# Routing weights as rows by DMA with a GpSimd multiply, two gate banks, and a listed order of two streams

## The edit

The weights of the experts are transposed once a chunk in fp32, written to a DRAM buffer and read back, for each pair, as two rows that the DMA spreads over 64 partitions each. GpSimd does the multiply with them, and the selection matmul, the bf16 split and VectorE's third multiply go. The gate matmuls write banks 0 and 2 in turn, and wait for the step before the last; the down matmul of a pair comes two steps later instead of one. The transposes move into turn 14 of the attention. The ring of expert weights has six places, with loads asked for two steps later. The two streams are merged by lists of run lengths (`t` token steps, `s` state steps) in place of costs.

```diff
-PER, RING = 1, 4
+PER, RING = 1, 6
+COMB_RING = 3
+COMB_TURN = 14
...
+MIDDLE = (
+    "8t 1s 4t 1s 2t 1s 4t 2s 1t 5s 1t 1s 2t 2s 1t 1s 1t 1s 2t 1s 1t 1s 1t 1s 4t 1s 2t 1s 2t 2s 1t 2s 1t "
+    "1s 1t 1s 1t 1s 1t 2s 5t 1s 3t 1s 1t 1s 2t 1s 1t 1s 1t 1s 2t 1s 1t 1s 1t 1s 3t 2s 1t 1s 1t 1s 1t 2s "
+    "1t 3s 1t 1s 1t 3s 3t 2s 5t 1s 3t 1s 2t 1s 1t 1s 1t 1s 1t 1s 1t 1s 1t 1s 1t 2s 1t 1s 1t 1s 1t 1s 1t "
+    "1s 1t 1s 1t 1s 2t 2s 1t 2s 1t 2s 1t 2s 1t 2s 2t 2s 1t 1s 4t 2s 1t 1s 3t 2s 2t 2s"
+)
...
+LAST = (
+    "9t 3s 1t 1s 3t 2s 1t 1s 1t 1s 2t 2s 2t 1s 1t 1s 1t 1s 2t 2s 2t 2s 2t 8s 1t 2s 1t 3s 1t 9s 1t 3s 1t "
+    "47s"
+)
...
-        comb_p = sb("comb_p", [P, TILES, 2, P // HALF_E, HALF_E], BF16)
-        combT = sb("combT", [P, 2, CHUNK], BF16)
+        combT = sb("combT", [E0, CHUNK])
+        comb_row = sb("comb_row", [P, COMB_RING, CHUNK])
...
-            tops = row(c, "rt_top", 5)
+            tops = row(c, "rt_top", 4)
             out = steps(c, "rt_logit")
             for n, step in enumerate(scores):
                 out.append(step)
                 if n % 3 == 2 and tops:
                     out.append(tops.pop(0))
-            return out + tops + steps(c, "o_turn moe o_T o_out rt_turn rt_T") + row(c, "moe", M)[1:]
+            return out + tops + steps(c, "o_turn moe o_T o_out") + row(c, "moe", M)[1:]
...
+        def merge(order, **streams):
+
+            out, taken = [], {name: 0 for name in streams}
+            for run in order.split():
+                name, count = run[-1], int(run[:-1])
+                out += streams[name][taken[name]:taken[name] + count]
+                taken[name] += count
+            assert all(taken[name] == len(streams[name]) for name in streams)
+            return out
 
         def merged(c):
             now, following = router(c), start0(c + 1)
             beside = now[:2] + following[:4] + now[2:4] + following[4:6] + now[4:6] + following[6:7] + now[6:] + following[7:]
-            tokens = end0(c) + beside + ffn_steps(c) + layer0(c + 1)
-            return merge(tokens, length(end0(c)), states(c))
+            return merge(MIDDLE, t=end0(c) + beside + ffn_steps(c) + layer0(c + 1), s=states(c))
 
         def last_chunk(c):
-            return merge(end0(c) + router(c) + ffn_steps(c), length(end0(c)), states(c), 1)
+            return merge(LAST, t=end0(c) + router(c) + ffn_steps(c), s=states(c))
...
+        def gate_bank(n):
+
+            return 2 if n % 2 else 0
...
+            def comb_load(c, pair):
+                if pair >= COMB_RING:
+                    sp.wait_ge(moe_h.sem, moe_h.at(c, pair - COMB_RING + 1))
+                for e in range(2):
+                    sp.dma_start(comb_row[e * INTER:(e + 1) * INTER, pair % COMB_RING, 0:N(c)],
+                                 t["comb_rows"][c, 2 * pair + e, 0:N(c)].partition_broadcast(INTER)).then_inc(comb_in[pair % COMB_RING].sem, 16)
+
+            def att(c, n):
+                if n == COMB_TURN + 1:
+                    sp.wait_ge(rt_ok.sem, rt_ok.at(c, 1))
+                    sp.dma_start(t["comb_rows"][c, :, 0:N(c)], combT[:, 0:N(c)]).then_inc(comb_stored.sem, 16)
+                if n == COMB_TURN + 2:
+                    sp.wait_ge(comb_stored.sem, comb_stored.at(c, 16))
+                    for pair in range(COMB_RING):
+                        comb_load(c, pair)
+
             def moe(c, n):
-                if n and n - 1 + RING < LOADS:
-                    experts(c, n - 1 + RING)
+                if n >= 2 and n - 2 + COMB_RING < PAIRS:
+                    comb_load(c, n - 2 + COMB_RING)
+                if n >= 3 and n - 3 + RING < LOADS:
+                    experts(c, n - 3 + RING)
...
+                elif n == COMB_TURN:
+                    rt_turn(c)
+                    pe.wait_ge(rt_ok.sem, rt_ok.at(c, 1))
...
-            def rt_turn(c, _):
+            def rt_turn(c):
                 pe.wait_ge(rt_v.sem, rt_v.at(c, rt_v.per(c)))
-                bank = pa[:, 2, :].bitcast(BF16)
-                for h in range(2):
-                    for k in range(T(c)):
-                        last = pe.transpose(bank[:, h * CHUNK + k * P:h * CHUNK + (k + 1) * P],
-                                            comb_p[:, k, h, :, :].rearrange("p a e -> p (a e)"), identb[:, :])
+                pe.wait_ge(pT_ok.sem, pT_ok.at(c, COMB_TURN))
+                for k in range(T(c)):
+                    last = pe.transpose(pa[0:E0, 2, k * P:(k + 1) * P], comb[:, k, :], ident[:, :])
                 last.then_inc(rt_ps.sem, 1)
...
                 pair = n - 1
-                pe.wait_ge(moe_s.sem, moe_s.at(c, n))
                 if pair % PER == 0:
                     load = pair // PER
                     arrived = w_in[load % RING]
                     pe.wait_ge(arrived.sem, arrived.at(c, 16 * (load // RING + 1)))
-                pe.matmul(pa[:, 0, 0:N(c)], expert(pair, 0), xT, start=True, stop=True).then_inc(moe_g.sem, 1)
+                pe.wait_ge(moe_s.sem, moe_s.at(c, n - 1))
+                pe.matmul(pa[:, gate_bank(n), 0:N(c)], expert(pair, 0), xT, start=True, stop=True).then_inc(moe_g.sem, 1)
                 pe.wait_ge(moe_up.sem, moe_up.at(c, n))
-                pe.matmul(pa[:, 1, 0:N(c)], expert(pair, 1), xT, start=True, stop=True)
-                if n == 1:
-                    pe.wait_ge(rt_ok.sem, rt_ok.at(c, 1))
-                else:
-                    pe.wait_ge(moe_h.sem, moe_h.at(c, n - 1))
-
-                h, i = divmod(pair, PAIRS // 2)
-                pe.matmul(pa[:, 2, 0:N(c)], sel_moe[:, i * P:(i + 1) * P], combT[:, h, 0:N(c)], start=True, stop=True).then_inc(moe_u.sem, 1)
-                moe_down(c, n - 1)
+                pe.matmul(pa[:, 1, 0:N(c)], expert(pair, 1), xT, start=True, stop=True).then_inc(moe_u.sem, 1)
+                if n >= 2:
+                    moe_down(c, n - 2)
                 if n == M - 1:
+                    moe_down(c, n - 1)
                     moe_down(c, n)
...
+                if n == COMB_TURN + 1:
+                    act.wait_ge(rt_ps.sem, rt_ps.at(c, 2))
+                    act.wait_ge(comb_stored.sem, comb_stored.at(c, 0))
+                    copy(combT[:, 0:N(c)], pa[0:E0, 2, 0:N(c)]).then_inc(rt_ok.sem, 1)
...
-            def rt_T(c, _):
-                act.wait_ge(rt_ps.sem, rt_ps.at(c, 2))
-                act.wait_ge(moe_u.sem, moe_u.at(c, 0))
-                bank = pa[:, 2, :].bitcast(BF16)
-                copy(combT[:, :, 0:N(c)], bank.rearrange("p (h n) -> p h n", h=2)[:, :, 0:N(c)]).then_inc(rt_ok.sem, 1)
-
             def moe(c, n):
                 act.wait_ge(moe_g.sem, moe_g.at(c, n + 1))
                 act.wait_ge(moe_s.sem, moe_s.at(c, max(n - 1, 0)))
 
-                act.activation(gate_act[:, n % 2, 0:N(c)], pa[:, 0, 0:N(c)], ACT.Tanh, scale=0.5).then_inc(moe_act.sem, 1)
+                act.activation(gate_act[:, n % 2, 0:N(c)], pa[:, gate_bank(n), 0:N(c)], ACT.Tanh, scale=0.5).then_inc(moe_act.sem, 1)
...
-            def rt_split(c, step, settle):
-                settle()
-
-                rest = comb[:, 0:T(c), :].rearrange("p k (h e) -> p k h e", h=2)
-                step(dve.tensor_copy(comb_p[:, 0:T(c), :, 0, :], rest))
-                settle()
-                step(dve.tensor_tensor(rest, rest, comb_p[:, 0:T(c), :, 0, :], ALU.subtract))
-                settle()
-                step(dve.tensor_copy(comb_p[:, 0:T(c), :, 1, :], rest))
-                settle()
-                step(dve.tensor_tensor(comb_p[:, 0:T(c), :, 2, :], rest, comb_p[:, 0:T(c), :, 1, :], ALU.subtract))
-
             def moe(c, n):
                 dve.wait_ge(moe_act.sem, moe_act.at(c, n + 1))
-                dve.scalar_tensor_tensor(up[:, n % 2, 0:N(c)], gate_act[:, n % 2, 0:N(c)], 1.0, pa[:, 0, 0:N(c)], ALU.add, ALU.mult)\
+                if n >= 3:
+                    dve.wait_ge(moe_h.sem, moe_h.at(c, n - 2))
+                dve.scalar_tensor_tensor(up[:, n % 2, 0:N(c)], gate_act[:, n % 2, 0:N(c)], 1.0, pa[:, gate_bank(n), 0:N(c)], ALU.add, ALU.mult)\
                     .then_inc(moe_s.sem, 1)
                 dve.wait_ge(moe_s.sem, moe_s.at(c, n + 1))
...
                 dve.wait_ge(moe_s.sem, moe_s.at(c, n + 1))
                 dve.wait_ge(moe_u.sem, moe_u.at(c, n + 1))
-                dve.wait_ge(moe_d.sem, moe_d.at(c, max(n - 1, 0)))
                 if n == 0:
                     dve.scalar_tensor_tensor(hid[:, 0, 0:N(c)], up[:, 0, 0:N(c)], 0.5, pa[:, 1, 0:N(c)], ALU.mult, ALU.mult)\
                         .then_inc(moe_up.sem, 1)
                     return
                 dve.tensor_tensor(up[:, n % 2, 0:N(c)], up[:, n % 2, 0:N(c)], pa[:, 1, 0:N(c)], ALU.mult).then_inc(moe_up.sem, 1)
-                dve.wait_ge(moe_up.sem, moe_up.at(c, n + 1))
-                dve.tensor_tensor(hid[:, n % 2, 0:N(c)], up[:, n % 2, 0:N(c)], pa[:, 2, 0:N(c)], ALU.mult).then_inc(moe_h.sem, 1)
...
+            def moe(c, n):
+                if n == 0:
+                    return
+                settle()
```

(61 more changed lines are left out.)

## The computation

```python
x = x + _L0_attn_ref(xn, ...) + _L0_ffn_ref(xn, ...)      # layer 0: attention, 64 experts
x = x + _L1_attn_ref(xn, ...) + _L1_ffn_ref(xn, ...)      # layer 1: two state-space blocks, 16 experts

# _L0_ffn_ref: HIDDEN 128, INTER 64, E 64, top 6 of the 4 best groups of 8
scores = jax.nn.sigmoid(logits) + gate_bias
topk_w, topk_i = lax.top_k(scores * mask, 6)
topk_w = topk_w / (topk_w.sum(-1, keepdims=True) + 1e-08)
comb = zeros((T, 64)).at[arange(T)[:, None], topk_i].add(topk_w)
h = silu(einsum('th,eih->eti', x, eg_w)) * einsum('th,eih->eti', x, eu_w)
routed = einsum('eti,ehi,te->th', h, ed_w, comb)

# _L1_attn_ref, for each of 16 states s, over time t:
h[t] = exp(dt[t] * A[s]) * h[t-1] + dt[t] * B[t, s] * u[t]
y[t] += C[t, s] * h[t]
```

## Baseline

| | before |
|---|---|
| median of three executions | 1685.42 us (1678.89 to 1688.52) |
| profiled execution: its time, its span | 1679.03 us, 1677.2 us |
| granted TensorE clock, mean of the span | 0.814 |
| TensorE busy | 1250.9 us (75%) |
| VectorE busy | 1243.1 us (74%) |
| ScalarE busy | 577.6 us (34%) |
| GpSimd busy | 414.6 us (25%) |
| DMA | 71.44 MB, mean 43 GB/s |

### Profiler output for the unedited kernel

One profiled execution on the slowest core, in us unless ns is written; L12 is line 12 of the kernel. 1 busy time (PEld: TensorE's weight loads), 2 busy tenths in 40 slices (PEclk: granted clock), 3 DMA queues, 4 the chain that ended last, 5 costly groups with the idle time before them and its releaser, 6 DMA issues. The chain is left out here.

```text
span 1677.2 us, 17433 instructions
## 1 busy us (share of the span) xinstructions
PE 1250.9 (75%) x5745; PEld 705.0 (42%) x5745; DVE 1243.1 (74%) x2032; ACT 577.6 (34%) x1269; POOL 414.6 (25%) x224
## 2 busy tenths in 40 slices
PE   5999974789867885579957796478976698675364
PEld 2774431347533432246733443234753343233142
DVE  4456759965599776994679975996559977895793
ACT  1332223235533224225433223332553322432431
POOL 3000004710054002740034200571005400251360
PEclk9559986897779997898669998789677999776656
DMA  6001211200012111110012121110001211110110
GB/s 194 3 1 47 71 40 51 75 1 1 5 63 77 47 55 47 48 51 1 1 45 66 56 60 38 55 47 1 2 7 61 82 43 49 41 61 0 47 54 7
DMA packets 49209, 71.44 MB, mean 43 GB/s; under 512 B 7744, under 2 KB 29664, under 8 KB 48992
## 3 DMA queue, kind: packets, MB, share of 16 engines
q1 hardware_dynamic: 47008, 69.28, 13.6%
q10 hardware_dynamic: 2112, 1.05, 0.2%
HBM read 69.00 MB, written 1.31 MB: 42 GB/s over the span
## 5 line engine op out<-in xcount | busy, mean ns | idle before, releaser
L1593 POOL TENSOR_TENSOR dBu<-du,b_row 128x1024 f32<-128x1024 f32 x120 | 298.3, 2486 | 216.0 <-DVE hs L1436 211.0
L980 ACT ACTIVATE pm<-dt,w_a_neg 128x512 f32<-128x512 f32 x128 | 88.5, 692 | 382.2 <-DVE hs L1432 381.9
L767 PE MATMUL pm<-bc_p,w_sel_bc 96*128 96x512 bf16 x128 | 58.4, 456 | 184.7 <-DVE hs L1445 165.1
L1436 DVE TENSOR_TENSOR_SCAN hs<-dA,state,dBu 128x512 f32<-128x512 f32 x128 | 174.7, 1365 | 0.0
L1432 DVE TENSOR_TENSOR_SCAN hs<-pm,state,dBu 128x512 f32<-128x512 f32 x128 | 163.4, 1277 | 5.6 <-POOL dBu L1593 5.3
L742 PE MATMUL pm<-w_ident,hs 128*128 128x128 f32 x1024 | 164.0, 314 | 0.0
L1445 DVE TENSOR_TENSOR hs<-hs,pm 128x1024 f32<-128x1024 f32 x128 | 156.4, 1222 | 5.8 <-PE pm L767 1.4
L742 PEld LDWEIGHTS pm<-w_ident,hs 128*128 128x128 f32 x1024 | 147.5, 164 | 23.4 <-issue 15.6
L904 ACT ACTIVATE rot<-pa 128x512 f32<-128x512 f32 x132 | 78.2, 592 | 221.0 <-PE pa L646 211.1
L1261 DVE SCALAR_TENSOR_TENSOR rot<-rot,pa 128x512 f32<-128x512 f32 x132 | 90.4, 685 | 72.6 <-ACT rot L904 72.4
L631 PE MATMUL pa<-prob,ring 128*128 128x512 f32 x256 | 131.1, 594 | 4.6 <-DVE prob L1272 4.6
(11 more groups left out here) (255 smaller groups left out, 2081.5 us busy)
## 6 DMA issues: line engine op xcount, KB each, us to landing
b_row<-b_rows SPq DMA_DIRECT2D x128, 256.0 KB, 3.2
ring<-in_experts SPq DMA_DIRECT2D x128, 192.0 KB, 2.3
tab<-in_tab SPq DMA_DIRECT2D x4, 1024.0 KB, 5.8
xin<-in_x SPq DMA_DIRECT2D x4, 256.0 KB, 2.9
w_expert_w<-in_expert_w SPq DMA_DIRECT2D x1, 1024.0 KB, 7.0
out_y<-fin ACTq DMA_DIRECT2D x4, 256.0 KB, 2.2
w_wq<-in_wq SPq DMA_DIRECT2D x1, 512.0 KB, 4.2
w_wk<-in_wk SPq DMA_DIRECT2D x1, 512.0 KB, 4.5
```

The lines of the kernel that those rows point to most:

```text
L1436: dve.tensor_tensor_scan(hs[:, i % 3, 1, 0:N(c)], dA[:, i % 2, 1, 0:N(c)], dBu[:, i % 2, 1, 0:N(c)], state[:, l, 1, s:s + 1], ALU.mult, AL ...
L1593: pool.tensor_tensor(dBu[:, i % 2, :, 0:N(c)], du[:, :, 0:N(c)], b_row[:, i % B_RING, 0:N(c)].unsqueeze(1).to_broadcast([P, HALVES, N(c)]) ...
```

## Expected

The prediction took VectorE as full where pairs run beside a scan, TensorE elsewhere. Gains of 27, 18 and a net 4 us made about 49, less 7 for couplings: 1,643 us, 1,605 to 1,680 in 8 cases of 10.

## Timing with the edit

New time over old: 0.9567, so faster.

The changed kernel takes 1611.78 us, median of four executions (1610.99 to 1612.57), against 1685.91 us for four of the kernel before. The ratio is 0.9567, 95% interval 0.9537 to 0.9596: 74 us faster.

The account below looks back on a forecast made before the run.

Parts of the forecast that it names:

- the new order of the two streams: Merging of token and state steps by the new lists over the whole kernel: counted as neutral, no gain or loss.
- VectorE's third multiply: One 687 ns multiply less per pair, paid in some 13 pairs a chunk beside a scan: 27 us over three chunks.
- The selection matmul: TensorE loses it in the other 89 pairs, counted at 200 ns each: 18 us in all.
- the split and its transposes: Ahead of the pairs, removing them gives 8 us; new transposes in attention's turn 14 take back about half.
- The gate banks: Two banks for the pairs' gate matmuls: matter only where TensorE waits, which is little; no size given.
- GpSimd and the DMA: Added multiply of about 1.2 us and 256 KB of rows a pair: both fit, 7 us given back for couplings.
- The feared other side: Scan addends queue behind pairs' multiplies, rows late in first chunk: near 1,705 us; chance of slower 0.12.

## Review

### Why the prediction was right on the time and wrong on the cause

The time was forecast as 1,643 us, with 1,605 to 1,680 us as the range; 1611.8 us lies inside it, near its fast end. That it does is in part luck. The forecast's terms make 42 us of gain, all from moved and removed work; that work turned out to be worth 15 to 20 us, and 50 us or more came from the order of the steps, for which the forecast counted nothing.

**Main cause.** The forecast called the new order of the two streams neutral. This is the step that failed. The kernel before takes 1629.0 us instead of 1683.6 when only the order of its steps is changed: 55 of the 74 us. The changed kernel with the old order takes 1668.3 us: all the rest of the change is then worth 15 us (at a lower granted clock, 0.784 to 0.803 against 0.81, so a part of the 57 us lost there may be clock). And with the old order put back only from the first attention step of a chunk to the output projection, the changed kernel has 0.9865 of the time of the kernel before instead of 0.9567: some 50 us lost.

There, the old order set the opening of the second state-space block (convolution, softplus, split of the C rows) beside the last attention steps, and its first scan behind all of them. VectorE, one queue, waited 3.0 us for ScalarE and then did the split, while TensorE waited 5.6 and 5.2 us for VectorE's last attention steps; in those 16 us TensorE was busy 4.5 us before the change. The new order starts the scan 21 us earlier against attention and has five attention steps left to run beside it: TensorE is busy 13.4 of 16 us there. Per merged chunk, of the 15 us that come back with the old stretch, 9 lie between the first attention maximum and the pairs, where TensorE is idle 20.4 us instead of 11.4 at the same granted clock of 0.68, and 6 in the pairs and scan behind it. The stretch that was put back also holds the end of the first state-space block, which was not tried by itself. The rows read for the forecast were of stretches with the pairs in them; this one was not looked at. The averages warned of it: neither engine is busy over 75% of the span.

**VectorE's third multiply, forecast at 27 us.** The place was right, the size too large. Put back on VectorE it costs 18.5 us (1630.3 us), and the first chunk's pairs take no longer for it (84.3 us against 83.9). 13 multiplies of 687 ns are 8.9 us a chunk; the scan of the second state-space block got shorter by 6.7. What was lost of the 8.9 is the coupling with GpSimd, below.

**The selection matmul, forecast at 18 us, with a net 4 us for the split and its transposes.** In the first chunk, where TensorE is full and nothing runs beside the pairs, the size is right: ScalarE's tanh of successive pairs, in the kernel before and the kernel after:

```profile
168.87 0.60 ACT L904 ACTIVATE rot<-pa 128x512 f32<-128x512 f32 x1 [2.19 <-PE pa L646]
...
171.66 0.60 ACT L904 ACTIVATE rot<-pa 128x512 f32<-128x512 f32 x1 [2.19 <-PE pa L646]
```

```profile
169.35 0.60 ACT L917 ACTIVATE rot<-pa 128x512 f32<-128x512 f32 x1 [1.98 <-PE pa L666]
171.93 0.60 ACT L917 ACTIVATE rot<-pa 128x512 f32<-128x512 f32 x1 [1.98 <-PE pa L666]
```

2.79 us a pair became 2.58, so 0.21 us, against 0.20 forecast; 32 pairs give 7 us, and the chunk's pairs take 83.9 us where they took 90.8. Over the whole kernel this does not show: the kernel with the new order alone (ratio 0.9689) and the one that has everything but the multiply on GpSimd (0.969) are equal, the second at a lower granted clock (0.80 against 0.81 to 0.82).

Part is given back in attention, where the weights' transposes now stand. In the second chunk TensorE waits there 4.8 us for VectorE and 2.8 us for ScalarE's copy. From the first attention maximum of a chunk to its first tanh the changed kernel takes 102.3, 97.2 and 102.3 us, the one with the new order alone 93.0, 94.2 and 99.9, with TensorE idle about as long in both (11.4 to 12.1 us and 9.9 to 12.0). The larger part of this is clock: 0.68, 0.73 and 0.68 against 0.77, 0.77 and 0.68, and in the third, where both are at 0.68, 2.4 us are left. Why the clock was lower, and whether it always is, stays open.

**The gate banks, forecast to matter little.** With one bank for every gate matmul the kernel took 1609.7 us, so this was right.

**GpSimd and the DMA, forecast to fit but for 7 us.** They fit. The rows are never the last thing waited for in the first chunk, where the DMA share went from 0.24 to 0.55. The feared other side, scans held back by addends that queue behind the pairs' multiplies, did not come: VectorE's first scan waits for an addend 5.3 us in the whole kernel, before and after alike. But GpSimd's pair multiply, which stands in its queue ahead of the addend, pushes the addend from right behind the second scan that releases it to beside the next one. The kernel with the new order alone:

```profile
485.20 1.26 DVE L1441 TENSOR_TENSOR_SCAN hs<-dA,state,dBu 128x512 f32<-128x512 f32 x1
...
486.63 2.37 POOL L1598 TENSOR_TENSOR dBu<-du,b_row 128x1024 f32<-128x1024 f32 x1 [3.35 <-DVE hs L1441]
```

The kernel after:

```profile
480.58 1.28 DVE L1431 TENSOR_TENSOR_SCAN hs<-pm,state,dBu 128x512 f32<-128x512 f32 x1
480.90 1.27 POOL L1564 TENSOR_TENSOR prob<-rot,comb_row 128x512 f32<-128x512 f32 x1 [0.70 <-DVE rot L1271]
...
481.78 1.47 DVE L1435 TENSOR_TENSOR_SCAN hs<-dA,state,dBu 128x512 f32<-128x512 f32 x1
...
482.30 3.10 POOL L1603 TENSOR_TENSOR dBu<-du,b_row 128x1024 f32<-128x1024 f32 x1
```

The scan takes 0.21 us more and the addend 0.73 us more, a pair. Over the 16 second scans of the second state-space block, one of which takes 2.33 us, it is 23.7 us against 20.2 with the multiply on VectorE: 3.6 us a chunk, which covers what the multiply's 8.9 us fell short by (8.9 less 6.7).

### What to carry to other kernels

When two streams share in-order queues, look first at the seams, where one stage ends and the next has not started: one 16 us window in each of three chunks, with TensorE busy 4.5 us of it, lay in the stretch whose order was worth some 50 us, while a VectorE multiply taken out of all 128 pairs gave 18.5. Put the waiting chain of one stream (here table functions and small split steps) early, and keep steps of the other stream to run beside the long stage that follows. And where a change alters both work and order, run each alone before believing a sum that comes out right.

### What the hardware showed that was not expected

VectorE and GpSimd slow each other only in some pairs of instructions. Over the kernel after, sorted by the trace's starts and ends, VectorE's second scan, with both tensor inputs in SBUF, takes 1,260 ns on average in the 64 cases that GpSimd covers for less than a fifth, and 1.46 to 1.48 us in the 36 that start while the pair multiply still runs. Where it starts while an addend runs it waits longer: 2.33 us for a scan that started 1.25 us before the addend's end, 3.3 us for one that started 0.1 us behind the addend (the kernel before has such scans too). The first scan, with one input in PSUM, takes 1,277 to 1,279 ns on average whether GpSimd covers it or not. The addend takes 2,356 ns beside no second scan, and 3,103 ns in the 50 cases where it overlaps one by 0.8 to 1.0 us. The rows' DMA is not the reason: with the same loads but the multiply on VectorE the second scan and the addend of that stretch took 1,260 and 2,365 ns. The clearest case is a subtraction on 32 partitions with two SBUF inputs, part of the split of the C rows: 2.71 us beside GpSimd's multiplies, 0.68 us with GpSimd idle. The Trainium skill, page "SBUF — State Buffer", section "SBUF: two separate sides", says that VectorE and GpSimd take a shared port pair as an exclusive lock for a whole instruction, whichever starts first, and on VectorE's side also where both inputs are in SBUF and GpSimd's instruction reads SBUF. The trace agrees: the addend that starts at 482.30 us takes 0.73 us more, and the scan beside it ends 0.95 us after that start; the scan that started 1.25 us before an addend's end took 1.07 us more. In both cases the second one loses 0.2 us less than the first one still runs.

Attention of the first chunk, the same steps in every kernel with the new transposes, took 83.7 us at a granted clock of 0.50 in one profile (43 to 127 us) and 75.8 us at 0.57 in another (43 to 119 us), with TensorE busy nearly throughout in both (81.9 and 73.5 us). A difference of some us between stretches of single profiles is therefore read as a cause here only where the granted clocks beside it agree, or where all chunks show it.
